# Softmax scaling moved to the context by SyncE's transfers, one context block, four buffers for masked scores and exponentials

### What is the reference?

```python
h = max(layernorm(x), 0)
agg = einsum('bij,bjf->bif', adj, h) / max(sum(adj, -1), 1e-6)
x = x + relu(concat([h, agg], 2) @ W.T)
h = max(layernorm(x), 0)
q, k, v = (split_heads(h @ w.T + b) for w, b in ((Wq, bq), (Wk, bk), (Wv, bv)))
scores = einsum('bhqd,bhkd->bhqk', q, k) * 32 ** -0.5 * (adj + adj)
ctx = einsum('bhqk,bhkd->bhqd', softmax(scores, -1), v)
x = x + merge_heads(ctx) @ Wo.T + bo
```

### What was edited?

ScalarE writes the row sums of all eight heads into columns of one tile, and the exponentials are transposed and used as they are. In slot 1 of the next iteration TensorE transposes the tile of sums, VectorE takes the reciprocals of its 16 rows, and SyncE writes them to device memory and reads them back with each row repeated over 32 partitions. VectorE multiplies the context by them, and GpSimd then does the rounding and the remainder. The context is one block in slot 4. Masked scores, maxima and exponentials have four buffers for two, and the transposes and the copies come one slot earlier. GpSimd also takes the first layer norm's scaling from VectorE, and its other work is put in other slots; on SyncE the mask's copy comes an iteration later and the stacks of heads 1 to 3 in a row.

```diff
-        attn = [sb(f"attn{p}", [P, T, N]) for p in range(2)]
-        attn_t = sb("attn_t", [P, H, T, N])
+        masked = [sb(f"masked{p}", [P, T, N]) for p in range(HELD)]
+        row_max, neg_max = sb("row_max", [P, HELD, T]), sb("neg_max", [P, HELD, T])
+        row_sums = [sb(f"row_sums{p}", [P, P]) for p in range(2)]
+        inv_rows = sb("inv_rows", [H * T, P])
+        inv_wide = sb("inv_wide", [P, T, N])
+        inv_dram = nc.dram_tensor("inv_dram", (G, T, T, P), F32, kind="Internal").ap()
+        probs = [sb(f"probs{p}", [P, T, N]) for p in range(HELD)]
+        ctx_norm = sb("ctx_norm", [P, T, N])
...
                         load_first_layer()
                 if there(i):
                     m = i
-                    stack(m, 1)
+
+                    wait_dma(sp, s_adjq, m)
+                    pass_waits(sp, s_passed)
+                    wait_count(sp, s_masked, m, H, -H)
+                    pass_waits(sp, s_passed)
+                    sp.dma_start(mask[m[1] % 2][:, :, :], adjq_sb[m[1] % 2][:, :, :]).then_inc(s_mask[m[1] % 2], 16)
+                if there(i, -2):
+                    m = shifted(i, -2)
+
+                    wait_dma(sp, s_inv_out, m)
+                    pass_waits(sp, s_passed)
+                    wait_count(sp, s_ctx_norm, m, 1, 0)
+                    pass_waits(sp, s_passed)
+                    for j in range(G):
+                        sp.dma_start(inv_wide[D * j:D * j + D, :, :],
+                                     inv_dram[j, :, :, :].rearrange("f t q -> f (t q)")
+                                     .unsqueeze(0).to_broadcast([D, T, N]))\
+                          .then_inc(s_inv_wide[m[1] % 2], 16)
...
                     stack(m, 0)
+                if there(i, -1):
+                    m = shifted(i, -1)
+
+                    wait_count(sp, s_inv, m, 1, 1)
+                    pass_waits(sp, s_passed)
+                    if there(m, -1):
+                        wait_dma(sp, s_inv_wide, shifted(m, -1), INV_INC)
+                        pass_waits(sp, s_passed)
+                    sp.dma_start(inv_dram.rearrange("g f t q -> (g f t) q"), inv_rows[:, :])\
+                      .then_inc(s_inv_out[m[1] % 2], 16)
             run(sp, iteration)
...
             def attn_transposed(i, g):
 
-                wait_count(pe, s_attn, i, H, g + 1)
+                wait_count(pe, s_exp, i, H, g + 1)
                 wait_count(pe, s_attn_copied, i, H, g - 1)
-                transposed(ps_t[g % 2], attn[g % 2]).then_inc(s_attn_t, 1)
+                transposed(ps_t[g % 2], probs[g % HELD]).then_inc(s_attn_t, 1)
+
+            def sums_transposed(i):
+
...
+                    pe.wait_ge(s_bias_copied, 1)
+                nc.tensor.transpose(ps_ctx[:, 0, :P], row_sums[i[1] % 2][:, :], ident[:, :]).then_inc(s_sums_t, 1)
...
 
-            def context(i, ft):
-
-                for c in range(T):
-                    for j in range(G):
-                        h = G * ft + j
-                        last = mm(ps_ctx[D * j:D * j + D, ft, :], v_sb[i[1] % 2][:, c, D * h:D * h + D],
-                                  attn_t[:, h, c, :], start=(c == 0), stop=(c == T - 1))
+            def context(i):
+
+                for ft, attn_t in enumerate((attn_t_first[i[1] % 2], attn_t_last)):
+                    for c in range(T):
+                        for j in range(G):
+                            h = G * ft + j
+                            last = mm(ps_ctx[D * j:D * j + D, ft, :], v_sb[i[1] % 2][:, c, D * h:D * h + D],
+                                      attn_t[:, j, c, :], start=(c == 0), stop=(c == T - 1))
                 return last
...
+                    if g == 1 and there(i, -1):
+                        sums_transposed(shifted(i, -1))
...
                         wait_count(pe, s_attn_copied, m, H, H)
-                        context(m, 1).then_inc(s_ctx, 1)
+                        wait_count(pe, s_v_copied, m, 1, 1)
+                        wait_count(pe, s_inv, m, 1, 1)
+                        context(m).then_inc(s_ctx, 1)
...
-                    if head_there(i, g - 3):
-                        attn_transposed(i, g - 3)
+                    if head_there(i, g - 2):
+                        attn_transposed(i, g - 2)
...
                         product(ps_front[0], h2t, W, first_m=WV).then_inc(s_v, 1)
-                    if g == 2 and there(i, -1):
...
             def exponentials(i, g):
 
-                p = g % 2
+                p = g % HELD
+                m = shifted(i, g // H)
+                column = T * T * (g % G) + T * (g // G)
                 wait_count(act, s_negmax, i, H, g + 1)
-                wait_count(act, s_attn, i, H, g - 1)
+                wait_count(act, s_attn_t, i, H, g + 1 - HELD)
+                if g % H == 0:
+                    wait_count(act, s_sums_t, m, 1, -1)
                 for t in range(T):
                     last = nc.scalar.activation(probs[p][:, t, :], masked[p][:, t, :], ACT.Exp,
                                                 bias=neg_max[:, p, t:t + 1], scale=SCALE2,
-                                                accum_out=row_sum[:, p, t:t + 1])
+                                                accum_out=row_sums[m[1] % 2][:, column + t:column + t + 1])
                 last.then_inc(s_exp, 1)
 
             def attn_copy(i, g):
 
                 wait_count(act, s_attn_t, i, H, g + 1)
                 used = shifted(i, g // H)
-                wait_count(act, s_ctx if g % H >= G else s_ctx_half, used, 1, 0)
-                nc.scalar.activation(attn_t[:, g % H, :, :], ps_t[g % 2][:, :, :], copy)\
+                if g % H < G:
+                    wait_count(act, s_ctx, used, 1, -1)
+                    held = attn_t_first[used[1] % 2]
+                else:
+                    wait_count(act, s_ctx, used, 1, 0)
+                    held = attn_t_last
+                nc.scalar.activation(held[:, g % G, :, :], ps_t[g % 2][:, :, :], copy)\
                   .then_inc(s_attn_copied, 1)
 
             def iteration(i):
                 for g in range(H):
-                    if head_there(i, g - 4):
-                        attn_copy(i, g - 4)
-                    if g == 4 and there(i, -1):
-                        m = shifted(i, -1)
...
             def masked_scores(i, g):
 
-                p, m = g % 2, (i[1] + g // H) % 2
+                p, m = g % HELD, (i[1] + g // H) % 2
                 wait_count(dve, s_scores, i, H, g + 1)
-                wait_count(dve, s_exp, i, H, g - 1)
+                wait_count(dve, s_exp, i, H, g + 1 - HELD)
...
+                    if g == 1 and there(i, -1):
+                        m = shifted(i, -1)
+
+                        wait_count(dve, s_sums_t, m, 1, 1)
+                        if there(m, -1):
+                            wait_dma(dve, s_inv_out, shifted(m, -1))
+                        v.reciprocal(inv_rows[:, :], ps_ctx[:H * T, 0, :P]).then_inc(s_inv, 1)
...
                     if g == 5 and there(i, -1):
                         m = shifted(i, -1)
 
-                        wait_count(dve, s_ctx_hi, m, 1, 1)
-                        v.tensor_tensor(ctxt[1][:, :, :], ps_ctx[:, :, :], f32(ctxt[0][:, :, :]), ALU.subtract)\
-                         .then_inc(s_ctx_lo, 1)
+                        wait_count(dve, s_ctx, m, 1, 1)
+                        wait_dma(dve, s_inv_wide, m, INV_INC)
+                        wait_count(dve, s_ctx_lo, m, 1, 0)
+                        v.tensor_tensor(ctx_norm[:, :, :], ps_ctx[:, :, :], inv_wide[:, :, :], ALU.mult)\
+                         .then_inc(s_ctx_norm, 1)
...
-                    if g == 6 and there(i, 4):
-                        m = shifted(i, 4)
-
-                        wait_count(dve, s_rstd1, m, 1, 1)
-                        wait_count(dve, s_y1t, m, 1, 0)
-                        normalised(y1, x_sb[m[1] % 2], mv1, rstd1).then_inc(s_y1, 1)
...
+                    if g == 2 and there(i, 3) and not filling(i):
+                        m = shifted(i, 3)
+
+                        wait_count(pool, s_at_hi, m, 1, 1)
+                        gp.tensor_tensor(at[1][:, :, :], adjt_sb[m[1] % 2][:, :, :], at[0][:, :, :].bitcast(F32),
+                                         ALU.subtract).then_inc(s_at_lo, 1)
+                    if g == 3 and there(i, 2):
                         m = shifted(i, 2)
...
@@ -835,21 +871,7 @@
                             wait_count(pool, s_y2, m, 1, 0)
...
                         wait_count(pool, s_var1, m, 1, 1)
                         gp.tensor_tensor(rstd1[:, :], var1[:, :], minus_half[:, :], ALU.pow)\
                           .then_inc(s_rstd1, 1)
+                        gp.tensor_scalar(neg_mean1[:, :], mv1[:, :, 0], -1.0, 0.0, ALU.mult, ALU.add)\
+                          .then_inc(s_neg_mean1, 1)
+                    if g == 6 and there(i, 4):
+                        m = shifted(i, 4)
+
+                        wait_count(pool, s_rstd1, m, 1, 1)
```

(89 more changed lines are left out.)

### What did one profiled run look like?

The page is one execution under the profiler, slowest core; times in us unless marked ns, Lnnn a source line. Parts: engine busy times, 40 slices in busy tenths (PEclk is TensorE's granted clock), DMA queues, the critical chain, the costliest instruction groups (busy, mean ns, idle before and its releaser), DMA issues.

```text
span 631.6 us, 21369 instructions
## 1 busy us (share of the span) xinstructions
PE 608.5 (96%) x5554; PEld 555.4 (88%) x5554; DVE 556.8 (88%) x2149; ACT 542.3 (86%) x1606; POOL 461.0 (73%) x1000
## 2 busy tenths in 40 slices
PE   7779999999999999999999999999999999999975
PEld 6778999999999999999999999999999999999764
DVE  5789999999998999999999999999999999998763
ACT  3349998989998898999888899988889988888995
POOL 3358778787778787777878777887877787876673
PEclk9999999999999999999999999999999999999999
DMA  5375565655666665566565555656555555654520
GB/s 183 89 197 142 155 168 149 184 134 148 154 158 166 158 165 132 148 164 163 149 175 152 135 145 166 169 147 173 152 135 155 158 166 158 177 151 117 127 75 35
DMA packets 50997, 94.30 MB, mean 149 GB/s; under 512 B 9233, under 2 KB 9234, under 8 KB 50962
## 3 DMA queue, kind: packets, MB, share of 16 engines
q1 hardware_dynamic: 50962, 93.89, 56.0%
HBM read 26.74 MB, written 8.39 MB: 56 GB/s over the span
## 4 chain that ended last, share of the span: by engine, by line
PE 88%; DVE 4%; issue 3%; ACT 3%; POOL 2%; POOLq 0%; DMA 0%; DVEq 0%; ACTq 0%; SPq 0%
PE ps_front L314 48%; PE ps_t L323 17%; PE ps_s L341 10%; PE ps_ctx L362 9%; PE ps_front L323 4%; ACT probs L504 2%; DVE masked L632 1%; POOL rstd L828 1%; DVE y L619 0%; DVE stats L603 0%; POOL attn L803 0%; DVE kq L763 0%; DVE l_sum L670 0%; ACT attn_t L514 0%; DVE out_sb L660 0%
## 5 line engine op out<-in xcount | busy, mean ns | idle before, releaser
L803 POOL TENSOR_SCALAR attn<-probs,inv_sum 128x256 f32<-128x256 f32 x512 | 255.8, 512 | 109.8 <-DVE inv_sum L642 41.8
L504 ACT ACTIVATE probs<-masked,neg_max 128x256 f32<-128x256 f32 x512 | 256.7, 507 | 52.9 <-POOL neg_max L793 51.5
L632 DVE CUSTOM_DVE_ANT_0 masked<-ps_s,mask 128x256 f32<-128x256 f32 x512 | 193.9, 416 | 24.3 <-PE ps_s L341 13.1
L323 PE MATMUL ps_t<-ident,attn 128*128 128x128 f32 x1024 | 155.8, 274 | 7.1 <-ACT attn_t L514 5.3
L514 ACT ACTIVATE attn_t<-ps_t 128x512 f32<-128x512 f32 x256 | 151.3, 591 | 0.5 <-PE ps_t L323 0.5
L323 PEld LDWEIGHTS ps_t<-ident,attn 128*128 128x128 f32 x1024 | 116.6, 140 | 21.9 <-issue 13.4
L341 PE MATMUL ps_s<-kq_stack 96*128 96x256 f32 x512 | 119.0, 314 | 0.0
L504 ACT ACTIVATION_READ_ACCUMULATOR probs<-masked,neg_max 128x1 f32 x512 | 99.9, 195 | 0.0
L341 PEld LDWEIGHTS ps_s<-kq_stack 96*128 96x128 f32 x512 | 77.7, 191 | 12.9 <-DVE row_max L632 12.3
L314 PE MATMUL ps_front<-w_hi,h1t_hi 128*128 128x256 f32 x256 | 74.6, 291 | 1.0 <-DVE h1t_lo L647 0.9
L314 PE MATMUL ps_front<-h2t_hi,w_hi 128*128 128x256 f32 x256 | 72.1, 281 | 1.7 <-DVE h2t_lo L728 1.7
(11 more groups left out here) (75 smaller groups left out, 1519.0 us busy)
## 6 DMA issues: line engine op xcount, KB each, us to landing
kq_stack<-kq SPq DMA_DIRECT2D x384, 128.0 KB, 2.7
x_sb<-x SPq DMA_DIRECT2D x32, 256.0 KB, 2.8
adjt_sb<-adjt SPq DMA_DIRECT2D x32, 256.0 KB, 4.3
adjq_sb<-adjq SPq DMA_DIRECT2D x32, 256.0 KB, 2.9
mask<-adjq_sb SPq DMA_DIRECT2D x32, 256.0 KB, 2.3
out<-out_sb SPq DMA_DIRECT2D x32, 256.0 KB, 2.8
w_raw<-w SPq DMA_DIRECT2D x2, 256.0 KB, 3.5
w_raw<-wq SPq DMA_DIRECT2D x1, 256.0 KB, 5.4
```

Source lines behind the costliest of these rows:

```text
L323: last = nc.tensor.transpose(dst[:, f, t * P:t * P + P], src[:, t, f * P:f * P + P], ident[:, :])
L504: last = nc.scalar.activation(probs[p][:, t, :], masked[p][:, t, :], ACT.Exp, bias=neg_max[:, p, t:t + 1], scale=SCALE2, accum_out=row_sum ...
L632: last = v.tensor_tensor_reduce(out=masked[p][:, t, :], in0=ps_s[p][:, t, :], in1=mask[m][:, t, :], scale=1.0, scalar=LOWEST, op0=ALU.mult ...
L803: last = gp.tensor_scalar(attn[p][:, t, :], probs[p][:, t, :], inv_sum[:, p, t:t + 1], 0.0, ALU.mult, ALU.add)
```

### How long did it take before?

| | |
|---|---|
| median of 3 runs | 634.75 us (633.97 to 634.81) |
| profiled execution | 633.49 us, span 631.6 us, granted clock 1.00 |
| busy share: TensorE, VectorE, ScalarE, GpSimd | 96%, 88%, 86%, 73% |
| busy from 200.00 to 219.60 us: TensorE, VectorE, ScalarE, GpSimd | 19.60, 18.26, 17.61, 14.72 us |
| busy from 0 to 40 us, same order | 31.46, 27.52, 14.68, 14.71 us |
| busy from 590 to 631 us, same order | 30.88, 21.89, 32.21, 23.01 us |
| chain of waits, whole span | TensorE 88%, VectorE 4%, issue 3%, ScalarE 3%, GpSimd 2% |
| one reciprocal of the sums (VectorE), 256 of them | 153 ns, 39.1 us busy |
| one copy of transposed attention (ScalarE) | 591 ns |
| rounding of the context (ScalarE) and its remainder (VectorE) | 590 and 681 ns |
| one 128x128 transpose | 274 ns |
| rounding of the adjacency on GpSimd, 128x512 | 624 ns |

### Did it help?

The kernel now needs 2.4% more time.

The changed kernel takes 649.83 us (median, 648.45 to 650.67), and the kernel before, run beside it, 634.78 us. The ratio is 1.0241, with a 95% interval of 1.0224 to 1.0258, so it is slower by 15.05 us. The span of the profiled execution is 648.1 us against 631.6 us.

A forecast was written before the change was run, and what follows sets the result against it. The prediction took TensorE to set the pace in the middle, with 32 batches 595 of the 631.6 us span. It summed 634.75 - 2 (middle) + 4 (end) = 636.8 us, say 637, range 631 to 643.

The forecast's parts named there:

- a middle faster by 2 us: Middle of the run: TensorE's net -0.09 us a batch, 32 times, gives -2.9 us, taken as -2.
- an end slower by 4 us: After the last exponential: new path 8.3 us against 4.5 us before, so +4 us, once.
- the sum for the middle: TensorE, per batch: 0.11 us added for a transpose, a 0.20 us seam removed, net -0.09 us.
- opens slack and shortens nothing: Middle: work taken from GpSimd (256 us) and VectorE (39 us), and four buffers, would not shorten it.
- its rival of 646 us: Every batch: GpSimd's two steps too late for the output product, 0.3 us each, making 646 us; no separate chance given.
- 0.11 us a batch for one transpose more: TensorE, each batch: one added transpose of the row sums, 0.11 us since four take 0.44 us.
- 0.20 us for scores that need 0.44 us behind a context block: TensorE, each batch: joining two context blocks removes one seam, scores at 0.44 us against 0.24 elsewhere.
- the 1 us that was said: Start of the run: filling was to stay within 1 us.
- The two transfers: End: inverse sums' transfers one behind the other, 2.3 us or a little more each, reckoned at 2.55 us a transfer.
- The transpose of the row sums: End: first step of the new path after the last exponential, 0.27 us.
- The reciprocals: End: step behind the transpose of the row sums in the new path, 0.3 us.
- the forecast 3.8 us: End: path from the last exponential, 4.5 us before and 8.3 us after, rounded in the prediction to +4 us.

### Why was the prediction wrong?

It said 637 us with a range of 631 to 643: a middle faster by 2 us, an end slower by 4 us. Measured were 649.83 us.

**The main cause is the place of one transfer in SyncE's program, which the prediction left out.** TensorE's scores of head 1 need keys and queries that SyncE stacks by transfer. The change put this stack from the second place in the iteration behind the mask's copy, four reads of the inverse sums, the adjacency, the output and the transposed adjacency. The adjacency waits for the mask's landing, about 3 us behind the mask's issue. So the stack's transfers came too late, and TensorE waited for stacks 12 times, 7.9 us in all. With only this stack issued earlier the kernel took 641.06 us, 8.8 us less of the 15.05 us lost, and the wait was gone. That is inside the stated range and 4 us above the forecast; this rest is the end.

With the stack left last, but the inverse sums' round trip taken out (a tile of ones in its place), TensorE waited for a stack once, 0.3 us, and the kernel took 636.24 us. Neither the place nor the added transfers do it alone; together they use up the time that the stack had. The margin is small: near 300 us the two kernels issue the stack 4.2 and 4.9 us behind the start of the context block, and TensorE waits 0.25 us in the second. Whether the round trip does its part by this delay or by the load that it puts on the DMA engines, no run separates. While the late stack was on its way in the changed kernel (299.35 to 305.32 us) the DMA engines were busy for 0.99 of the time.

**The step that failed** is the sum for the middle. It was counted on TensorE alone, and what the change does to the others was put down as "opens slack and shortens nothing". The new order on SyncE stood at nothing in it, without a reason. In its place the runs showed a middle slower by 7.4 us from batch 0 to batch 26, where 2 us less were forecast. That the chain of before held only TensorE pieces shows that nobody was late then. It does not show how late each could come. The prediction asked this of GpSimd's two steps, rounding and remainder of the context (its rival of 646 us), and not of SyncE, whose order the diff changed most. GpSimd's steps did not hold the output product once before 600 us.

**TensorE's own part of the middle was right in its sign, not in its terms.** The prediction added 0.11 us a batch for one transpose more, which is what it took. It took off 0.20 us for scores that need 0.44 us behind a context block and 0.24 us elsewhere. That did not happen: one of the eight scores still took 0.44 us, now just ahead of the joined block. What fell was the context itself, 1.86 us against 2 x 1.00 us. Together that is 0.03 us less a batch and not 0.09 us. With the stack early a batch took 18.54 us against 18.58 us, and the 26 batches behind the first 1.2 us less. That the sum's 2 us lie near it is in part luck. Filling stayed within the 1 us that was said: batch 0 was 0.80 us late in the changed kernel.

**The end was mis-sized: 4 us were said, 8.05 us came.** From the end of the last exponential to the output's addition the trace has 7.2 us before (621.10 to 628.31) and 15.3 us after (629.50 to 644.76). The chain of waits after:

```profile
631.34 0.85 PE ps_t L350 x4
632.20 0.23 PE ps_ctx L385
...
632.45 0.95 DVE inv_rows L707
...
633.55 1.35 DMA inv_dram<-inv_rows
...
636.15 0.42 SPq L277
...
636.62 2.17 DMA inv_wide<-inv_dram
...
638.87 0.70 DVE ctx_norm L771
...
639.78 0.62 POOL ctxt_hi L906
...
640.44 1.31 POOLq L89
...
641.79 2.94 PE ps_front L341 x12
```

- The two transfers were sized well: 5.4 us from the end of the reciprocals (633.40) to the landing (638.79), where 5.1 us stood in the sum. Taking them out of the kernel with the stack early made it 5.0 us faster (641.06 to 636.09 us). The Trainium skill ("DMA: Bandwidth & Descriptors", Anatomy of one DMA) puts a fixed cost of about 2.0 us on a transfer that GpSimd issues, most of it until the last byte is confirmed. These are issued by SyncE. The trace agrees for the read of 64 KB, 2.17 us, and not for the write of 8 KB, 1.35 us.
- The transpose of the row sums came 2.6 us later than the sum had it, at 632.42 us, 2.9 us behind the last exponential. It stands in TensorE's program behind the output product of the batch before, and that product waited for GpSimd's remainder until 628.97 us.
- The reciprocals took 0.95 us and not 0.3 us.
- The last product took 2.94 us, against 1.72 us before and in no sum of the prediction. The granted clock had fallen. These are the windows of the changed kernel from 604.00 to 629.80 us and from there to 645.00 us; the granted clock is the third number from the end, 1.00 and then 0.72:

```profile
604.00:629.80 25.80, 19.83 (x187) 15.89 (x186) 14.86 (x64) 24.02 (x82) 8.95 (x21) 1.00 0.43 113
629.80:645.00 15.20, 8.31 (x61) 6.63 (x59) 2.57 (x4) 1.46 (x3) 1.88 (x2) 0.72 0.10 36
```

From 626.45 us to 628.97 us TensorE ran only four transposes (from 627.28 us, 0.63 us). In the product behind that its matmuls first stood 0.12 us apart and from 629.9 us on 0.21 us apart, and those of the last product stood 0.21 us apart throughout: the lower level, 1.2 GHz.

These four come to 0.3, 2.6, 0.65 and 1.2 us over the sum, 4.8 us. The path of before was longer than its sum too, by 1.0 us of gaps beside the product, and the path of after has 0.5 us of gaps: that leaves the 4.2 us that the end's difference is over the forecast 3.8 us.

**The sum that the runs give**, by medians and in this order: stack order 8.8 us, round trip at the end 5.0 us, all the rest 1.3 us, together 15.05 us. The last term is 1.4 us gained up to batch 26 and 3.3 us lost behind it in the trace of the kernel with the stack early and no round trip, together 1.9 us, which leaves 0.6 us between single profiled executions and the medians.

**Left open:** why the stack waits are frequent up to 200 us and rare from there (5.6 us from 40 to 200 us, 1.6 us from 200 to 600 us), and how the 3.3 us split among the order on TensorE, the reciprocals, GpSimd's steps and the clock. The trace argues for all four, no run separates them. That the lighter engines are of use showed itself from the other side: with rounding and remainder of the context back on ScalarE and VectorE (late in the iteration, stack early) the kernel took 646.02 us instead of 641.06 us, and TensorE then waited 9.4 us for ScalarE's copies.

### What carries over to other kernels?

When a diff reorders or lengthens the program of an engine that only issues transfers, write down for each transfer when it must land and what now stands ahead of it, waits for landings above all; an engine with no busy time in the table can set the pace. Issues that stand inside a wait which is there anyway cost little, as the four reads here did, so read the distances from a timeline before adding them up. A chain that holds one engine alone says who is the limit now, and nothing of how much room the others have. A row of small steps through memory that is hidden in the middle comes out in full at the end, and there also behind whatever its engines' programs put ahead of it.

### What was not expected of the hardware?

- A reciprocal of 16x128 values on VectorE takes 939 ns (all 32 within 939 to 944), where one of 128x2 took 153 ns: 126 elements more in each partition for 786 ns, so 6.2 ns each, an estimate from these two shapes. The multiplication of 128x512 values beside it takes 682 ns. The 2048 sums of a batch cost less in this form (0.94 us against 8 x 0.153 us), but where one batch waits for them it waits 0.94 us and not 0.15 us.
- The same stack transfers of 128 KB landed after 2.7 us in the kernel before, 3.6 us in the changed one and 2.4 us with head 1's stack early, though the last two move the same bytes. With the stack last and no round trip it was 3.3 us, though that kernel moves no more bytes than the one before. So the landing time follows where in the queue's work they are issued, and not the bytes alone.
- With the stack early, one execution's last round trip took longer than in the changed kernel: from the issue of the write at 624.68 us to that of the first read at 628.15 us went 3.47 us, where the changed kernel needed 1.51 us (633.55 to 635.06). One such landing is in full on the path at the end.
